# Gathering the second layer's A rows behind a weight block, and one weight block of layer one ahead of the transposes

## What was changed

In layer one, TensorE runs the second w0 block ahead of a0's transposes, and waits once for the whole remainder of x before it adds x; VectorE makes bw_lo ahead of t_raw. The eight gathers of `a_raw` start only when the first up block has landed, and the last gather of B waits for no block. SyncE's waits on the gathers move from blocks 2 to 5 of its list to blocks 4 to 7, and its ninth block waits for the first part of B. In layer two, the up half of weight block 1 goes ahead of the rank product on TensorE, and the same on ScalarE and VectorE.

```diff
@@ -190,8 +190,10 @@
             pieces.sort(key=lambda piece: piece[0] + 2 * (piece[1] == 2))
             sp.wait_ge(a0_in, 16)
             for n, (j, s, arrived) in enumerate(pieces):
-                if n in (2, 3, 4, 5):
-                    sp.wait_ge(a_in[(2, 4, 6, 7)[n - 2]], 16)
+                if n in (4, 5, 6, 7):
+                    sp.wait_ge(a_in[2 * n - 7], 16)
+                if n == 8:
+                    sp.wait_ge(b_in[0], 16)
                 sp.dma_start(ffn_raw[:, j, s], t["ffn"][j, s]).then_inc(arrived, 16)
             for tiles in OUT_CUTS:
                 for m in range(*tiles):
@@ -211,11 +213,11 @@
             gather(a0_raw[:], a0_in, t["a0"], ids0)
             gather(b0_raw[:], b0_in, t["b0"], ids0)
             pool.wait_ge(row_ready, 2)
+            pool.wait_ge(up_in[0], 16)
             for i in range(NSEQ):
                 gather(a_raw[:, i], a_in[i], t["a"], seq_rows[:, 0, i:i + 1])
             cut = BGU_FIRST * 2 * P
             gather(b_raw[:, 0:cut], b_in[0], t["b_first"], ids1)
-            pool.wait_ge(gate_in[3], 16)
             gather(b_raw[:, cut:], b_in[1], t["b_rest"], ids1)
 
         @block.scalar
@@ -301,15 +303,15 @@
 
 
             wgu_split(1, 0)
-            for i in range(NSEQ):
-                act.wait_ge(a_in[i], 16)
+            wgu_split(1, 1)
             for q in range(NQ):
+                for i in range(q * QS, (q + 1) * QS):
+                    act.wait_ge(a_in[i], 16)
                 for s in range(2):
                     nc.scalar.copy(agu_hi[:, :, q, s].rearrange("p k c r -> p c k r"),
                                    agu_raw[:, q * QS:(q + 1) * QS, s]).then_inc(agu_hi_ready, 1)
-            wgu_split(1, 1)
+            wgu_split(2, 0)
             bgu_split(0)
-            wgu_split(2, 0)
             act.wait_ge(rankgu_done, 1)
             parts = rank_bank[:].rearrange("p (q part n) -> p q part n", q=NQ, part=2)
             nc.scalar.copy(ranklo_sb[:], parts[:, :, 1]).then_inc(ranklo_ready, 1)
@@ -425,11 +427,11 @@
                  a0T_hi[:].rearrange("p k c -> p (k c)")).then_inc(a0T_lo_ready, 1)
             w0_rest(2)
             w0_rest(3)
+            dve.wait_ge(bw_hi_ready, 1)
+            rest(bw_lo[:], b0_raw[:], bw_hi[:]).then_inc(bw_lo_ready, 1)
             dve.wait_ge(rank0_done, 1)
             dve.wait_ge(mask_in, 16)
             nc.vector.tensor_tensor(t_raw[:], rank_bank[:, 0:TOK], mask_sb, ALU.mult).then_inc(t_raw_ready, 1)
-            dve.wait_ge(bw_hi_ready, 1)
-            rest(bw_lo[:], b0_raw[:], bw_hi[:]).then_inc(bw_lo_ready, 1)
             t_rest(1)
             wgu_rest(0, 0)
             wgu_rest(0, 1)
@@ -441,15 +443,15 @@
 
 
             wgu_rest(1, 0)
+            wgu_rest(1, 1)
             for q in range(NQ):
                 for s in range(2):
                     dve.wait_ge(agu_hi_ready, 2 * q + s + 1)
                     part = (slice(None), slice(None), q, s)
                     rest(agu_lo[part].rearrange("p k c r -> p c k r"), agu_raw[:, q * QS:(q + 1) * QS, s],
                          agu_hi[part].rearrange("p k c r -> p c k r")).then_inc(agu_lo_ready, 1)
-            wgu_rest(1, 1)
+            wgu_rest(2, 0)
             bgu_rest(0)
-            wgu_rest(2, 0)
             dve.wait_ge(ranklo_ready, 1)
             parts = rank_bank[:].rearrange("p (q part n) -> p q part n", q=NQ, part=2)
             nc.vector.tensor_tensor(ranksum_sb[:], parts[:, :, 0], ranklo_sb[:], ALU.add).then_inc(ranksum_ready, 1)
@@ -615,15 +617,15 @@
 
             w0_tiles(0, range(0, 2))
             w0_tiles(0, range(2, KT))
+            w0_tiles(1)
             pe.wait_ge(const_in, 16)
             pe.wait_ge(a0_in, 16)
             for k in range(KT):
                 last = nc.tensor.transpose(a0T_bank[:, cols(k)], a0_raw[:, cols(k)], ident_raw)
             last.then_inc(a0T_done, 1)
-            w0_tiles(1)
             pe.wait_ge(ident_ready, 1)
+            x_wait(KT - 1)
             for m in range(KT):
-                x_wait(m)
                 mm(out_tile(m), ident[:], x_lo[:, m])
                 mm(out_tile(m), ident[:], x_hi[:, m])
             pe.wait_ge(a0T_hi_ready, 1)
@@ -657,6 +659,7 @@
                                x1_parts[:, k, 1], start=(k == 0 and s == 0))
             last.then_inc(wgu_used, 2)
             gu_weights(1, 0)
+            gu_weights(1, 1)
 
             pe.wait_ge(agu_lo_ready, 2 * NQ)
             for k in range(KT):
@@ -667,7 +670,6 @@
                     last = mm(rank_bank[:, place:place + QT], lo, x1_parts[:, k, 0, toks],
                               stop=(k == KT - 1 and q == NQ - 1))
             last.then_inc(rankgu_done, 1)
-            gu_weights(1, 1)
             gu_weights(2, 0)
             gu_weights(2, 1)
             pe.wait_ge(tgu_lo_ready, 2)
```

## The program it belongs to

```python
# layer one, S=32 tokens a sequence, 512 -> 512, rank 16, one adapter per sequence
y = x + x @ W0.T + bias + (x @ A0[ids0].T) @ B0[ids0].T
# layer two, F = 1376, rank 16, one adapter per sequence
gate = y @ Wg.T + 0.5 * (y @ Ag[ids1].T) @ Bg[ids1].T
up   = y @ Wu.T + 0.5 * (y @ Au[ids1].T) @ Bu[ids1].T
act  = silu(gate) * up
out  = y + act @ Wd.T + 0.5 * (act @ Ad[ids1].T) @ Bd[ids1].T
```

## Baseline

| what | value |
|---|---|
| median of 3 runs | 92.01 us |
| profiled execution, its own time | 91.48 us |
| span of its slowest core (3) | 89.9 us |
| TensorE busy | 77.0 us (86%) |
| VectorE / ScalarE busy | 52.3 us (58%) / 45.1 us (50%) |
| GpSimd busy | 12.2 us (14%) |
| moved by DMA | 14.55 MB, mean 162 GB/s |
| chain that ended last | TensorE 85%, issue 5%, DMA 4% |

### Profiler output for the unedited kernel

One profiled execution on the slowest core, in us unless ns is written; L12 is line 12 of the kernel. 1 busy time (PEld: TensorE's weight loads), 2 busy tenths in 40 slices (PEclk: granted clock), 3 DMA queues, 4 the chain that ended last, 5 costly groups with the idle time before them and its releaser, 6 DMA issues.

```text
span 89.9 us, 1968 instructions; the slowest of 8 cores (87.1 to 89.9 us)
## 1 busy us (share of the span) xinstructions
PE 77.0 (86%) x600; PEld 75.9 (84%) x600; DVE 52.3 (58%) x118; ACT 45.1 (50%) x109; POOL 12.2 (14%) x16
## 2 busy tenths in 40 slices
PE   0008539997899999999999999999999999999970
PEld 0007439996899999999999999999999999999960
DVE  2122705205889369899999986969194431725330
ACT  0633508103798069668779747666380603533140
POOL 0077778710000400000000000000000000000000
PEclk9999999999999999999999999999999999999999
DMA  0489996997999999999999800000000000000014
GB/s 1 137 233 275 304 309 154 249 272 179 302 282 323 317 304 327 301 291 361 327 333 334 283 19 4 0 0 4 0 7 0 0 0 0 7 0 0 0 73 160
DMA packets 7609, 14.55 MB, mean 162 GB/s; under 512 B 1072, under 2 KB 2096, under 8 KB 7472
## 3 DMA queue, kind: packets, MB, share of 16 engines
q1 hardware_dynamic: 6192, 10.37, 37.0%
q0 software_dynamic: 832, 3.47, 12.3%
q10 hardware_dynamic: 576, 0.59, 2.3%
HBM read 13.91 MB, written 0.52 MB: 160 GB/s over the span
## 4 chain that ended last, share of the span: by engine, by line
PE 85%; issue 5%; DMA 4%; DVE 2%; ACT 1%; SPq 0%; DVEq 0%; ACTq 0%
PE gu_bank L522 45%; PE out_bank L522 30%; PE rank_bank L522 8%; DMA w_raw<-w_first_dram 4%; PE gu_bank L621 1%; DVE bw_lo L362 1%; DVE x_raw L516 1%; DVE t_lo L362 0%; ACT x_hi L278 0%; SPq L181 0%; DVE t_raw L430 0%; ACT wgu_hi L282 0%; DVEq L515 0%; DVEq L429 0%; DVEq L428 0%
## 5 line engine op out<-in xcount | busy, mean ns | idle before, releaser
L522 PE MATMUL gu_bank<-x_parts,wgu_hi 128*128 128x256 f32 x176 | 25.3, 283 | 0.0
L522 PEld LDWEIGHTS gu_bank<-x_parts,wgu_hi 128*128 128x128 f32 x176 | 23.0, 192 | 0.0
L522 PE MATMUL out_bank<-h_parts,wd_hi 128*128 128x256 f32 x88 | 16.4, 283 | 0.0
L362 DVE TENSOR_TENSOR wgu_lo<-ffn_raw,wgu_hi 128x512 fp32r<-128x512 f32 x22 | 15.1, 689 | 0.9
L522 PE MATMUL gu_bank<-x_parts,wgu_lo 128*128 128x256 f32 x88 | 15.1, 283 | 0.0
L522 PEld LDWEIGHTS out_bank<-h_parts,wd_hi 128*128 128x128 f32 x88 | 13.7, 192 | 0.0
L239 ACT CAST wgu_hi<-ffn_raw 128x512 fp32r<-128x512 f32 x22 | 13.3, 615 | 0.0
L522 PEld LDWEIGHTS gu_bank<-x_parts,wgu_lo 128*128 128x128 f32 x88 | 12.6, 192 | 0.0
L522 PE MATMUL out_bank<-h_parts,wd_lo 128*128 128x256 f32 x44 | 12.5, 283 | 0.0
L522 PE MATMUL out_bank<-x_hi,wgu_hi 128*128 128x256 f32 x16 | 4.5, 375 | 7.0 <-ACT x_hi L278 6.6
L390 DVE TENSOR_TENSOR h_raw<-gu_bank,silu_sb 128x256 f32<-128x256 f32 x11 | 4.6, 422 | 9.7 <-ACT silu_sb L262 9.7
(11 more groups left out here) (86 smaller groups left out, 118.9 us busy)
## 6 DMA issues: line engine op xcount, KB each, us to landing
ffn_raw<-ffn_dram SPq DMA_DIRECT2D x33, 256.0 KB, 11.3
w_raw<-w_dram SPq DMA_DIRECT2D x3, 256.0 KB
x_raw<-x_dram ACTq DMA_DIRECT2D x2, 128.0 KB, 3.7
w_raw<-w_first_dram SPq DMA_DIRECT2D x2, 128.0 KB, 4.0
x_raw<-x_dram ACTq DMA_DIRECT2D x1, 256.0 KB
out_dram<-x_raw SPq DMA_DIRECT2D x1, 256.0 KB, 2.3
out_dram<-x_raw SPq DMA_DIRECT2D x2, 128.0 KB, 1.9
a_raw<-a_dram,rows_sb POOLq DMA_INDIRECT x9
```

Of the source, the lines that this page charges most:

```text
L362: return nc.vector.tensor_tensor(lo, raw, f32(hi), ALU.subtract)
L522: return nc.tensor.matmul(out, w, v, start=start, stop=stop, skip_group_check=True)
```

## Timing with the edit

Run time went up by 8.0%.

| what | before | after |
|---|---|---|
| median | 91.97 us (91.12 to 92.26, 4 runs) | 100.95 us (99.09 to 101.46, 4 runs) |
| ratio | | 1.080, 95% interval 1.068 to 1.092 |
| profiled execution | 91.48 us | 99.09 us |
| spans of cores 0 to 3 | 89.4, 89.5, 89.2, 89.9 us | 95.0, 95.7, 97.3, 94.7 us |
| spans of cores 4 to 7 | 87.1, 88.9, 88.7, 87.9 us | 96.7, 97.5, 96.5, 96.7 us |

The account below looks back on a forecast made before the run. The prediction took TensorE alone to bound the kernel from 24.92 us to the last store. Layer one's 3.3 us gain less stalls of 0.8 and 0.9 gave 1.6 us less: 90.4 us, range 88.8 to 91.9.

Parts of the forecast that it names:

- layer one would end 3.3 us earlier: Layer one: second w0 block fills TensorE's idle wait for a0, 2.3 us, plus earlier faster pace, 0.8 us, 0.2 allowed.
- a0 would land at about 10.5 us: Layer one's start: a0 at about 10.5 us, plus at least 4.9 us for the up block, starts the gathers at 15.
- the last A rows would land 2.5 us after their gather's issue: Ahead of layer two's rank product: last gather issued at about 24 us, landing near 26.5.
- The stall in front of the second layer's rank product: Layer two: TensorE, done with both halves of block 1, waits for the A rows' remainders; 0.8 us lost.
- The prediction's own 28 less 27.3 us: Same stall: A rows' casts and remainders end at about 28 us; TensorE wants them at 27.3.
- The uncovered part of the chain behind the rank product: Layer two: 3.8 us through ScalarE and VectorE to tgu_lo, covered by only 24 matmuls (2.9 us); 0.9 us stall.
- The way to slower that the prediction named: Gathers and b_first land 3 to 4 us later, ScalarE waits for b_first ahead of the rank copy; about 93.0 us.
- The premise behind the whole sum: From 24.92 us to the last store TensorE alone holds the chain; only earlier work and layer two's rank chain matter.

## Review

### Why the prediction was wrong

It gave 90.4 us and a chance of 0.10 to slower by over 2%; the kernel took 100.95 us in the median, and its ratio to the kernel before is 1.080 (1.068 to 1.092; 99.09 beside 91.48 us in the profiled executions). The main cause is the late start of the eight gathers of A rows. With GpSimd's and SyncE's part of the change alone, and the compute order of before, the kernel took 101.8 us in one run. And with the changed order kept and the gathers started at about 7, 13 and 17 us, the four cores of the die on which no signal of TensorE came late (cores 4 to 7, 4 to 7 and 0 to 3) had median spans of 89.5, 92.5 and 95.3 us. It is not the only cause: with GpSimd's wait for the up block alone taken out, which puts the gathers back to 7 us, the kernel still took 98.9 us, since on cores 0 to 3 TensorE's signals then came late (spans of 91.6 to 97.2 us, beside 88.2 to 90.2 on cores 4 to 7). With eight plain loads in the gathers' place neither the long wait nor the late signal was there, and the kernel still took 99.0 us in the median and 95.05 at best, as B's first part and the weight blocks behind it were late.

- That layer one would end 3.3 us earlier, with the second weight block run in the wait for a0, was right. ScalarE's first cast of x1 starts at 19.48 instead of 23.51 us on core 3 and at 19.37 instead of 22.51 on core 5: 4.0 and 3.1 us (1.4 to 4.0 over the eight cores).
- That a0 would land at about 10.5 us once the other gathers were out of its way was wrong. SyncE's loads, which wait for it, start at 12.6 us on core 3, as before. With that the gathers behind the first up block start at 16.4 to 17.9 us and not at 15, though that block landed 3.3 us after its issue on core 3 and not 4.9.
- That the last A rows would land 2.5 us after their gather's issue was wrong: on core 3 it is issued at 26.13 us and they are used at 30.09, 4 us. The stall in front of the second layer's rank product, which the prediction put at 0.8 us, is 4.8 to 6.6 us on cores 0 to 3. This is the term that failed most. On core 3 it is 4.0 us short: 2.1 from the start of the gathers, 1.5 from their landing, and 0.4 because TensorE wanted them earlier still. (The prediction's own 28 less 27.3 us is 0.7.)
- A term was missing: the clock. On core 3 TensorE's granted clock is 0.79, 0.50 and 0.86 in the three stretches from 28 to 40 us, where it was 1.00 before, and the sixteen matmuls of the rank product take 3.4 us instead of 1.8, each counted from the first one's start to the next matmul's.
- The uncovered part of the chain behind the rank product was put at 0.9 us and is about 1.4: on core 3 the matmuls behind the product start at 35.13, 24 of them at full pace would have ended at 38.0, and those that need its result start at 39.40, behind tgu_lo, which ends at 39.10. The mechanism was right.
- Another term was missing: what stands behind the gathers. B's first part is gathered after the A rows and SyncE holds its ninth block for it, so on core 3 that block and the next are split only at 39.94 and 40.76 us, and the first silu, which stands behind them on ScalarE, starts 1.9 us after its matmuls begin instead of 1.0: 0.9 us more.
- Together, on core 3: -4.0 + 4.8 + 1.6 + 1.4 + 0.9 = 4.7 us, and its span grew by 4.8 (89.9 to 94.7).
- On cores 4 to 7, TensorE itself comes later still. On core 5 the A remainders end at 32.88 us, yet the rank product ends at 39.1, since the up half of block 1, whose operands were ready at 25.0, runs only then:

```profile
25.57 0.70 PE L524 MATMUL gu_bank<-x_parts,wgu_lo 128*128 128x256 f32 x2
29.39 0.28 PE L524 MATMUL gu_bank<-x_parts,wgu_lo 128*128 128x256 f32 x1 [3.11 <-issue]
31.96 0.37 PE L524 MATMUL gu_bank<-x_parts,wgu_lo 128*128 128x256 f32 x1 [2.30 <-issue]
34.26 2.06 PE L524 MATMUL gu_bank<-x_parts,wgu_hi 128*128 128x256 f32 x8 [1.93 <-issue]
```

These are lines of core 5's timeline in the changed kernel, with no wait for another engine in them. The rank product starts at 36.97 us, 4.1 us after its operands were ready. The span grew by 8.6 us, of which the terms of core 3 explain only a part; such idle time of TensorE that no wait explains is 5.9 to 8.0 us in all on each of cores 4 to 7, and none of it stands on cores 0 to 3.

- The way to slower that the prediction named (gathers and B's first part 3 to 4 us later, ScalarE waiting) is what happened in kind; its 93.0 us left out the clock and cores 4 to 7.
- The premise behind the whole sum, that loads are ahead of TensorE everywhere but at the gathers, was wrong as well. With GpSimd and SyncE put back and only the engines' order changed, the kernel took 97.1 us: on cores 0 to 3 a signal of TensorE came 5 to 7 us late, and on cores 4 to 7, without that, layer one's gain was used up by a weight block that landed 1.7 to 4.8 us after it was wanted (spans of 87.6 to 90.6 us beside 87.1 to 88.9).

What was not predictable from the rows and stays open in its mechanism is the late signal. The evidence: it was seen on one die at a time, and only while the gathers of A rows were under way or landing. With the same order on TensorE, the cast that waits for a0's transposes started at 13.5 to 14.4 us on all eight cores when the gathers began at 17, and at 17.1 to 22.1 on cores 0 to 3 when they began at 7. With plain loads of as many bytes no core of either die showed it. The gathers alone do not make it either: in the kernel before, with gathers from 7 to 16 us, that cast started at 13.4 to 14.4 us on all eight cores. The idle time of TensorE without a wait has the same pattern: in the changed kernel it is on cores 4 to 7 alone, with the gathers' part alone, without SyncE's waits, and with the gathers from 13 us on it is on cores 0 to 3 alone (up to 7.2, 5.7 and 4.9 us), and with plain loads on none. Whether the two are one thing was not tried. Why a gather under way should hold TensorE, and which die it strikes, no run here shows, and whether the profiler's own records take part in it was not tried.

### What to carry to other kernels

Before a transfer is put behind another, write down the whole chain that then hangs on it (here up block, eight gathers at 1.3 us each, 4 us of landing, B's gather, the blocks held for B) and price every link from a measured row, never from what emptier queues might give. If a gap of several microseconds on TensorE can come of it, add what follows at half the clock. And freeing an engine early only pays if the data it then asks for is there: look at the arrival of the next two blocks, not only at the one in the diff.

### What was not expected of the hardware

- A signal or completion of TensorE that reaches ScalarE up to 8 us late on the cores of one die, while indirect gathers are in flight: transposes recorded at 13.4 us, the cast that waits for them at 20.6, in the kernel with the engines' order alone. The Trainium skill's "Perfetto Trace Analysis", section "Summary: the profiler window per engine type", says that TensorE's end in a profile is an estimate and that the way of its signal is not in it; these rows agree in that only the waiting engine shows the delay.
- a0's rows landed no earlier when the eight gathers behind them were taken away: the loads that wait for them start at 12.3 to 13.0 us on the eight cores, and at 12.1 to 13.2 before. So those gathers had not been what they waited for.
- Plain loads of as many bytes, issued by SyncE behind the same wait, had the A remainders ready at 26.3 to 28.0 us, against 31.5 to 33.1 us by GpSimd's gathers on cores 0 to 3. They were issued in 3.2 us instead of 9.0 and each landed no faster (5.2 us from the last one's issue to its use on core 3, against 4.0).
